# Another order of the steps in an attention and mixture-of-experts layer: values, visits, score steps, layer norm pieces and input transposes

### Which function is being tuned?

```python
x = L0_attn_x                                   # 8 x 512 x 256, float16
xn = _layernorm(x)                              # in float16
# attention: 16 heads of 16
Q, K, V = xn @ qw, xn @ kw, xn @ vw
Q, K = rope(Q), rope(K)
score = Q @ K.T / sqrt(256), causal mask, softmax in float32
attn = (weights @ V) merged @ ow
# experts: 16 routed (weights of the best 8, normalised) and one shared
scores = sigmoid(_l2norm(xn) @ _l2norm(gate_w).T); top_k(scores, 8) -> combine
y_e = (silu(xn @ w_gate[e]) * (xn @ w_up[e])) @ w_down[e]
out = x + attn + sum_e combine[:, e] * y_e + shared
```

### Which lines change?

The values of group 0 and 1 are spread between the score steps in 10 steps instead of 16, and the fills come one step sooner. The second visit of units 3 to 5 goes behind the second half of down. The transposes and evacuations that close the maxima, and the first score steps, come a unit sooner. One unit more has its silu wholly on ScalarE. The layer norm of b + 2 is cut in six pieces, in units 10 to 15; the two that scale it and take its norm stand in units 14 and 15. The transposes of the input of b + 2 go between the halves of the last down. Values of group 0 wait for one of the two output evictions, not both. No arithmetic is changed.

```diff
-VISITS = {(2, 0): (0, 0), (2, 1): (1, 0), (3, 1): (1, 1), (3, 2): (2, 0), (4, 1): (1, 2), (4, 2): (2, 1),
-          (5, 1): (1, 3), (5, 2): (2, 2), (6, 1): (0, 1), (6, 2): (3, 0), (7, 1): (0, 2), (7, 2): (3, 1),
-          (8, 1): (0, 3), (8, 2): (3, 2), (9, 1): (2, 3), (10, 1): (3, 3)}
+VISITS = {(2, 0): (0, 0), (2, 1): (1, 0), (3, 1): (1, 1), (3, 3): (2, 0), (4, 1): (1, 2), (4, 3): (2, 1),
+          (5, 1): (1, 3), (5, 3): (2, 2), (6, 1): (0, 1), (6, 2): (3, 0), (7, 1): (0, 2), (7, 2): (3, 1),
+          (8, 1): (0, 3), (8, 2): (3, 2), (9, 0): (2, 3), (9, 2): (3, 3)}
...
-STEPS = NG * NT
-SILU_UNITS = 10
+VALUES = [[(0, 0)], [(0, 1), (1, 0)], [(0, 2), (1, 1)], [(0, 3), (1, 2)], [(1, 3)], [(2, 0), (2, 1)], [(2, 2)], [(2, 3)],
+          [(3, 0), (3, 1)], [(3, 2), (3, 3)]]
+STEPS = len(VALUES)
+NVALUES = NG * NT
+VALUE_NO = {gj: k + 1 for k, gj in enumerate(gj for step in VALUES for gj in step)}
+SILU_UNITS = 11
+PIECES = 6
...
-    early = {0: ["xT"], 1: ["logits"], 2: ["qk0", "route"], 3: ["qk1", "rope0"], 4: ["qk2", "rope1"],
-             5: ["qk3", "rope2"], 6: ["v01", "rope3"], 8: ["cT"], 10: ["v23"]}
+    early = {0: ["logits"], 1: ["qk0", "route"], 2: ["qk1", "rope0"], 3: ["qk2", "rope1"], 4: ["qk3", "rope2"],
+             5: ["v01", "rope3"], 6: ["cT"], 7: ["v23"]}
...
-    for part in range(4):
-        gaps[11 + part, 2].append(f"ahead{part}")
+    for piece, where in enumerate(((10, 0), (10, 2), (11, 2), (12, 2), (14, 2), (15, 2))):
+        gaps[where].append(f"ahead{piece}")
     for k, where in enumerate(VISITS):
         gaps[where].append(k)
-    gaps[11, 1] += ["m01", "m23"]
+    gaps[10, 1] += ["m01", "m23"]
     for t in range(EARLY // 2):
-        gaps[12 + t, 1].append(f"quad{t}")
+        gaps[11 + t, 1].append(f"quad{t}")
...
-                sp.wait_ge(out_taken, 3 + 2 * b)
+                sp.wait_ge(out_taken, 4 + 2 * b)
...
-                    if ahead and e == 16:
+                    if ahead and e == 13:
                         root(b + 2)
                     if e < UNITS:
                         times_c(b, e)
+                    if more and 12 <= e <= UNITS:
+                        causal(b + 1, e - 12)
+                        if e == UNITS:
+                            causal(b + 1, e - 11)
                     if e >= 1:
                         low(b, e - 1)
-                    if more and 13 <= e < UNITS:
-                        causal(b + 1, e - 13)
                 if ahead:
                     inverse_norm(b + 2)
                 if more:
-                    for q in range(UNITS - 13, EARLY):
+                    for q in range(UNITS - 10, EARLY):
...
-            def body(b, more):
+            def body(b, more, ahead):
                 for k in range(STEPS):
-                    if k in (4, 8):
-                        take_oT(b, k // 4 - 1)
+                    if k in (4, 5, 8):
+                        take_oT(b, {4: 0, 5: 1, 8: 2}[k])
...
-                        if gap == 1 and 1 <= e <= UNITS:
+                        if gap == 1 and 1 <= e < UNITS or gap == 3 and e == UNITS:
                             high(b, e - 1)
                         if more:
                             for name in FILLS[e, gap]:
                                 task(b + 1, name)
+                if ahead:
+                    task(b + 2, "xT")
...
+            def scale(n, part):
+
                 k = LN_STEPS * n
                 if part == 0:
-                    for piece in range(4):
-                        centre(n, piece)
-                else:
                     dve.wait_ge(ln_pow, 2 * n + 1)
                     dve.reciprocal(rstd[:, :], std16[:, :]).then_inc(ln, 1)
                     dve.wait_ge(ln, k + 7)
                     for t in range(NT):
                         last = dve.tensor_scalar(xn[:, t, :], xn[:, t, :], rstd[:, t:t + 1], None, ALU.mult)
                     last.then_inc(xn_done, 1)
+                else:
...
-                    if k in (6, 10):
-                        normalise(b, k // 4 - 1)
+                    if k in (5, 6):
+                        normalise(b, k - 5)
...
-                                        centre(b + 2, int(name[5]))
+                                        piece = int(name[5])
+                                        if piece < 4:
+                                            centre(b + 2, piece)
+                                        else:
+                                            scale(b + 2, piece - 4)
...
-                    layernorm(b + 2, 1)
...
-            dve.memset(osb[:, 0, 0:1], 0.0).then_inc(out_taken, 1)
-            dve.wait_ge(out_taken, 1)
+            dve.memset(osb[:, 0, 0:1], 0.0).then_inc(out_taken, 2)
+            dve.wait_ge(out_taken, 2)
...
-                        pe.wait_ge(out_taken, 1 + 2 * b)
+                    if g < 2:
+                        pe.wait_ge(out_taken, 1 + g + 2 * b)
...
-                    values(b, k // NT, k % NT)
+                    for g, j in VALUES[k]:
+                        values(b, g, j)
                     if k < 8:
                         scores(b, EARLY // 2 + k)
-                    if k in (5, 9, 13):
-                        outputs_by_token(b, k // NT - 1)
+                    if k in (4, 5, 8):
+                        outputs_by_token(b, {4: 0, 5: 1, 8: 2}[k])
...
+                        if e == UNITS + LAG - 1 and gap == 2 and ahead:
+                            task(b + 2, "xT")
```

More of the change, by code:

```diff
@@ L75, in fill_tables @@
         gaps[where].append(name)
-    for part in range(4):
-        gaps[11 + part, 2].append(f"ahead{part}")
+    for piece, where in enumerate(((10, 0), (10, 2), (11, 2), (12, 2), (14, 2), (15, 2))):
+        gaps[where].append(f"ahead{piece}")
     for k, where in enumerate(VISITS):
         gaps[where].append(k)
-    gaps[11, 1] += ["m01", "m23"]
+    gaps[10, 1] += ["m01", "m23"]
     for t in range(EARLY // 2):
-        gaps[12 + t, 1].append(f"quad{t}")
+        gaps[11 + t, 1].append(f"quad{t}")
     return steps, gaps
 STEP_FILLS, FILLS = fill_tables()
-AHEAD = ["ahead0", "ahead1", "ahead2", "ahead3"]
-ALL_FILLS = ["ln0", "ln1"] + [name for names in STEP_FILLS for name in names] + [name for e in range(UNITS + LAG) for gap in range(4)
+AHEAD = [f"ahead{piece}" for piece in range(PIECES)]
+ALL_FILLS = ["ln0", "ln1", "xT"] + [name for names in STEP_FILLS for name in names] + [name for e in range(UNITS + LAG) for gap in range(4)
                                                                for name in FILLS[e, gap] if name not in AHEAD]
@@ L419, in task @@
                     if not isinstance(n, int) or n > 0:
-                        act.wait_ge(pv_done, STEPS * n)
+                        act.wait_ge(pv_done, NVALUES * n)
                     act.activation(vaug[:, :, :, 0:HD], v16[:, :, :].rearrange("p t (h d) -> p t h d", h=NH),
@@ L434, in exp_step @@
                 if g >= 2:
-                    act.wait_ge(pv_done, STEPS * b + NT * (g - 2) + j + 1)
+                    act.wait_ge(pv_done, NVALUES * b + VALUE_NO[g - 2, j])
                 act.activation(probs[:, g % 2, 2 * pr:2 * pr + 2, POFF[j]:POFF[j] + n], ps[:, 2 * pr:2 * pr + 2, 0:n],
@@ L439, in take_oT @@
             def take_oT(b, g):
-                act.wait_ge(pv_done, STEPS * b + NT * (g + 1))
+                act.wait_ge(pv_done, NVALUES * b + VALUE_NO[g, NT - 1])
                 if g >= 1:
@@ L471, in body @@
                             exp_step(b, EARLY + 2 * k + pr)
-                take_oT(b, NG - 2)
                 act.preload_act_table(ACT.Silu)
@@ L509, in _ @@
                     act.activation(gwT[:, 0, :, :], gate_ps[:, :, 0:E], ACT.Copy, scale=WS).then_inc(gate_hi, 1)
-            with act.Fori(0, B - 1) as b:
-                body(b, True)
-            body(B - 1, False)
+            task(1, "xT")
+            with act.Fori(0, B - 2) as b:
+                body(b, True, True)
+            body(B - 2, True, False)
+            body(B - 1, False, False)
         @block.vector
@@ L546, in centre @@
                     dve.tensor_scalar(vare16[:, :], var16[:, :], LN_EPS, None, ALU.add).then_inc(ln, 1)
-            def layernorm(n, part):
+            def scale(n, part):
                 k = LN_STEPS * n
                 if part == 0:
-                    for piece in range(4):
-                        centre(n, piece)
-                else:
                     dve.wait_ge(ln_pow, 2 * n + 1)
@@ L572, in layernorm @@
                     dve.tensor_tensor(ssq[:, :], sq2[:, :, 0], sq2[:, :, 1], ALU.add).then_inc(ln, 1)
+            def layernorm(n, part):
+                for piece in (range(4) if part == 0 else range(2)):
+                    (centre if part == 0 else scale)(n, piece)
             def logits(n):
@@ L681, in body @@
                     take_xnT(b + 1)
-                if ahead:
-                    layernorm(b + 2, 1)
                 dve.wait_ge(xres_in, 16 * (b + 1))
@@ L936, in _ @@
             pe.wait_ge(ow_ready, 1)
```

(8 more changed lines are left out.)

### Where does the old version spend its time?

One profiled execution on the slowest core, in us unless ns is written; L12 is line 12 of the kernel. 1 busy time (PEld: TensorE's weight loads), 2 busy tenths in 40 slices (PEclk: granted clock), 3 DMA queues, 4 the chain that ended last, 5 costly groups with the idle time before them and its releaser, 6 DMA issues.

```text
span 874.5 us, 17322 instructions
## 1 busy us (share of the span) xinstructions
PE 747.3 (85%) x6338; PEld 414.8 (47%) x6338; DVE 544.2 (62%) x942; ACT 479.4 (55%) x735; POOL 483.4 (55%) x562
## 2 busy tenths in 40 slices
PE   3645989879997899979898799978999798997997
PEld 1321555435564355534555355643555355552564
DVE  5781667765777657756677657776677557730333
ACT  2777724675265743667246752657426672475442
POOL 4258355754457445672557634574456735573575
PEclk9856999999999999999999999999999999996999
DMA  8504011210221111120112101110111201121000
GB/s 214 169 1 193 15 49 49 97 48 2 65 79 68 29 48 48 48 96 2 48 48 96 48 2 68 76 70 28 48 48 48 84 2 48 54 91 37 2 1 25
DMA packets 25482, 50.05 MB, mean 57 GB/s; under 512 B 2912, under 2 KB 19184, under 8 KB 21360
## 3 DMA queue, kind: packets, MB, share of 16 engines
q1 hardware_dynamic: 25456, 49.73, 17.0%
HBM read 45.27 MB, written 4.46 MB: 57 GB/s over the span
## 4 chain that ended last, share of the span: by engine, by line
PE 59%; DVE 18%; issue 10%; ACT 8%; POOL 4%; DVEq 0%; ACTq 0%; DMA 0%; POOLq 0%
PE psum L867 12%; PE psum L885 11%; PE psum L877 11%; PE psum L835 7%; DVE qkpad L609 7%; ACT probs L436 5%; PE psum L795 3%; DVE xn L558 3%; PE psum L798 3%; PE psum L781 3%; PE psum L820 2%; DVE xn L542 2%; PE psum L848 2%; PE psum L896 2%; DVE act L637 2%
## 5 line engine op out<-in xcount | busy, mean ns | idle before, releaser
L344 POOL TENSOR_TENSOR act<-act,cbc 128x512 f32<-128x512 f32 x136 | 172.4, 1268 | 277.9 <-DVE act L644 277.9
L609 DVE TENSOR_REDUCE qkpad<-psum 128x4 f16<-128x512 f32 (+3 forms) x128 | 190.3, 1493 | 60.4 <-PE psum L798 60.3
L885 PE MATMUL psum<-wd,hhi 128*128 128x256 f16 x1088 | 189.4, 274 | 1.3 <-POOL hlo L348 1.3
L436 ACT ACTIVATE probs<-psum 128x1024 f32<-128x1024 f32 (+3 forms) x256 | 166.0, 701 | 43.1 <-PE psum L820 42.2
L348 POOL TENSOR_TENSOR hlo<-act,hhi 128x512 f16<-128x512 f32 x136 | 157.4, 1157 | 0.0
L452 ACT ACTIVATE act<-psum 128x512 f32<-128x512 f32 x80 | 47.9, 598 | 197.2 <-PE psum L867 197.2
L885 PE MATMUL psum<-wd,hlo 128*128 128x256 f16 x544 | 148.3, 273 | 0.0
L867 PE MATMUL psum<-xnT,wg 128*128 128x512 f16 x544 | 139.8, 379 | 4.2 <-DVE act L637 4.1
L335 POOL TENSOR_SCALAR_AFFINE_SELECT probs<-probs 128x256 f32<-128x256 f32 x256 | 112.4, 463 | 54.6 <-ACT probs L436 53.6
L877 PE MATMUL psum<-xnT,wu 128*128 128x512 f16 x544 | 139.7, 379 | 0.0
L644 DVE SCALAR_TENSOR_TENSOR act<-psum,act 128x512 f32<-128x512 f32 x136 | 94.0, 691 | 48.0 <-PE psum L877 41.0
(11 more groups left out here) (105 smaller groups left out, 803.8 us busy)
## 6 DMA issues: line engine op xcount, KB each, us to landing
cbc<-c_scratch SPq DMA_DIRECT2D x32, 1024.0 KB, 4.7
out_y<-mT SPq DMA_DIRECT2D x16, 256.0 KB, 2.3
xn<-in_L_attn_x SPq DMA_DIRECT2D x8, 256.0 KB, 3.1
cbc<-in_L_ffn_w_down SPq DMA_DIRECT2D x1, 2048.0 KB, 9.9
xres<-in_L_attn_x SPq DMA_DIRECT2D x8, 256.0 KB, 2.8
c_scratch<-cT SPq DMA_DIRECT2D x8, 32.0 KB, 1.6
qkvw<-in_L_attn_qw SPq DMA_DIRECT2D x1, 128.0 KB, 2.5
qkvw<-in_L_attn_kw SPq DMA_DIRECT2D x1, 128.0 KB, 2.7
```

Source lines behind the costliest of these rows:

```text
L344: pool.tensor_tensor(a, a, cbc[:, e, :], ALU.mult).then_inc(h_done, 1)
L436: act.activation(probs[:, g % 2, 2 * pr:2 * pr + 2, POFF[j]:POFF[j] + n], ps[:, 2 * pr:2 * pr + 2, 0:n], ACT.Exp, scale=1.0 / 16.0).then_i ...
L609: dve.tensor_reduce(qkpad[:, i, 4 * g:4 * g + 4, HD], max_banks(n, k)[:, :, 0:P * (i + 1)], AX_X, ALU.max).then_inc(max_done, 1)
L885: last = mm(out_t[t], h[:, e % 4, tok], wd[:, part, e, :], start=False, stop=(e == UNITS - 1 and h is hlo), skip_group_check=True)
```

### How fast was the old version?

| | before |
|---|---|
| time, median of 3 (lowest to highest) | 879.51 us (875.09 to 880.91) |
| profiled execution: time / span | 876.3 us / 874.5 us |
| granted TensorE clock, mean | 0.958 |
| busy in the span: PE, DVE, ACT, POOL | 747.3, 544.2, 479.4, 483.4 us |
| experts stage, 408.7 to 486.5 us: PE, DVE, ACT, POOL busy | 70.69, 55.69, 39.18, 45.15 us |
| attention stage, 486.5 to 509.0 us: PE, DVE, ACT, POOL busy | 18.59, 13.75, 16.74, 11.46 us |
| mean exponential (line 436), row maximum (line 609) | 0.701, 1.493 us |

### What happened to the run time?

The edit hardly moved the run time (+0.39%).

The changed kernel takes 880.45 us (median of 20, 874.91 to 882.04), the kernel before 875.63 us (median of 20): a ratio of 1.0039, 95% interval 1.0023 to 1.0054. The forecast was 851, counted from the 879.5 us of the first three runs. The span grew from 874.5 to 879.5 us.

What follows compares the result with a forecast made beforehand. TensorE was taken to bound the kernel, with gaps of about 11 us per period; 1.6 + 1.5 + 1.0 - 1.0 + 1.0 = 4.1 us, times 7 is 29 us, from 879.5 to 851 us, range 836 to 867 (8 in 10).

Steps and rivals of the forecast that it cites:

- Visits: Second visits in units 3 to 5: row maximum wait covered by both down halves, 1.6 us per period won.
- Attention stage: Packing the values could win 3.5 us, but group 1's outputs need group 0 normalised; 1.0 us per period won.
- That leaves 1.0 us: Attention: routing and first normalisation come only some 1.7 us sooner, so 1.0 us of a possible 3.5 is won.
- Tail: Sooner score steps win perhaps 1.5 us; first values waiting for one eviction, and transposes lying there, win 1.0 us more.
- the way to the other side: Scaling pieces overload VectorE, group 1's outputs stall TensorE 3 us: two more microseconds lost than won per period, 893 us; slower 0.04.
- Units 9 to 16: Scaling of 3.67 us in unit 14 delays VectorE's silu half, ScalarE gets more work: 1.0 us per period lost.
- Score steps a unit sooner take perhaps 1.5 us of this: Tail: TensorE idles 0.67, 1.72, 1.01 and 1.05 us; earlier score steps win perhaps 1.5 us of it.

### Why was the prediction wrong?

A gain of 29 us was forecast (851 us, from 4.1 us in each of seven periods) and none came: 880.45 against 875.63 us. The main cause is that TensorE's list was packed past what VectorE can deliver, in three places, so that the waits that were taken out came back as waits for VectorE, one of them by way of GpSimd. TensorE's idle time in the fourth period was 11.0 us before (101.36 long, 90.32 busy) and 10.4 after (104.44, 94.04). The longest of the new waits is in the attention stage: TensorE stands 3.46 us at the output transposes of head group 1, which need group 0 normalised, and this normalisation is in VectorE's list behind routing and three ropes. Its granted clock is then 0.59 over 4 us. With routing alone one step earlier in the lists, the transposes unmoved, the wait fell to 0.24 us and the kernel took 848.36 us, 32 us less. The stretch that grew most is another one: units 9 to 15, by 3.07 us in each of the first six periods.

- **Visits, forecast 1.6 us less per period: right, measured 1.8.** The second visit of units 3 to 5 is covered by both halves of down, and the three units fell from 15.25 to 13.44 us. The terms were less exact than their difference: the idle time taken out was 0.72 us a unit in TensorE's timeline, not 1.0, and less of a wait stayed than was forecast. Made alone in the kernel before, this move gave 866.73 against 875.76 us.

- **Attention stage, forecast 1.0 us less: wrong, 0.77 more in the fourth period and 0.54 more in the mean of six.** The chain was read rightly: the first normalisation was forecast 1.7 us sooner against the start of the stage, and came 1.7 us sooner (17.1 us after the first values before, 15.3 after). The step that failed is "That leaves 1.0 us". TensorE's idle time in the stage did not fall, 3.90 us before and 4.18 after: waits for exponentials, 0.90 us the longest, were exchanged for the one of 3.46. And the forecast had no term for the clock. Over the 23.27 us of the stage it was 0.93, which is worth some 1.6 us; the 21.7 us that would be left are less than the 22.50 of before mainly because the logits, 0.5 us of TensorE, now come ahead of the first values, in the tail. With routing one step earlier the stage took 18.63 us, all of it at full clock. Moving the transposes two steps later instead left the stage at 20.02 us, since group 2 then waited 0.85 us for the same chain, and the kernel at 861.09 us.

- **Tail, forecast 1.5 + 1.0 us less: wrong, none in the mean of six periods.** The sooner score steps and the single eviction did shrink their waits (1.72 and 1.05 us became 0.67; 1.01 became 0.47). But the layer norm's last piece, 3.1 us of VectorE in unit 15, held silu and the product of unit 16 back. GpSimd's list has the weighting of unit 16 ahead of the low part of unit 15, so down of unit 15 waited 2.06 us for work that its own unit didn't need. In the fourth and sixth period the granted clock fell behind this wait, to 0.88 over the tail, which makes the 13.95 us of the fourth out of 12.39. With that piece one unit later the wait fell to 0.21 us, the tail to 10.72, and the kernel took 866.05 us. The step that failed is the sum: the forecast put a price on the piece that scales and left this one out. It named the load of both, about 9 us in two units, only as the way to the other side. The Trainium skill, "PSUM — Partial Sum Buffer", section "Engine vs sequencer instructions", says that the queues of ScalarE, VectorE and GpSimd are strictly first in, first out; the trace agrees: at 483.76 GpSimd weights unit 16, and the low part that down waits for comes only at 485.40.

- **Units 9 to 16, forecast 1.0 us more: too small, 3.07 us more in units 9 to 15.** In unit 9 two visits, each with a maximum over 384 or 512 columns, now stand where one stood, and TensorE waits 0.78 and 0.25 us for the maxima; the unit took 5.68 us instead of 3.73. Gates 13 and 14 (the first matmuls of these units) wait 0.29 and 1.10 us for VectorE's half of silu, the latter behind the centring, now in unit 12. The forecast had looked to ScalarE and to the scaling here, and had the maxima nowhere; the scaling took 3.06 us in unit 14, not 3.67, and gates 15 and 16 did not wait behind it. With visits, closing transposes, score steps and the switch from silu to tanh put back one unit (in a kernel with the two losses above already mended), these units fell from 28.85 to 25.70 us, the rest of the period grew by 0.86, and the kernel went from 845.90 to 830.00 us. So for "Score steps a unit sooner take perhaps 1.5 us of this" the runs show 0.86 us won in the tail and 3.15 lost in the units.

- **Not in the sum: the last sequence's attention stage.** It has no fills, and before it ran at a granted clock of 0.66; after, with two value groups between score steps, at 0.91. It fell from 24.77 to 18.84 us. This hides more than half of the 10.8 us that the first six periods grew by. It is in part luck: in the same order of steps this stage took 17.21 us at a clock of 1.00 with the layer norm piece one unit later.

Taken together, the mean of the first six periods: -1.82 + 3.07 - 0.01 + 0.54, and 0.03 elsewhere, = +1.8 us, against a forecast of -4.1; the tail missed by 2.5 us, units 9 to 15 by 2.1, the attention stage by 1.5. How often the clock falls behind a wait differs from period to period. In the second period both kernels had a mean clock of 0.983, and the change cost 0.6 us; in the fourth it was 1.000 before and 0.967 after, and the change cost 3.08. That each of the three losses is one of its own is shown by the runs: the first two undone together (transposes two steps later, piece one unit later) gave 845.90 us, close to the sum of the single gains, and the third another 15.9 us. With all three out, the rest of the change is worth 5.2% (830.00 against 875.76 us). Routing one step earlier was not tried in that kernel.

### What carries over to other kernels?

When filler work is packed into one engine's gaps, the end of each new slot has to be compared with when the engines that feed it can be done, in their own list order: a slot is too early if its input lies behind a long chain elsewhere, and it can be better to move the head of the chain forward (here one small exponential, 32 us) than to move the slot back (19 us). In a list that two units share, work of the later unit placed ahead of work of the earlier one makes the earlier wait for the later's inputs. Here a gap filled sooner was worth something only where the units that take the work in have slack on every engine, not on TensorE alone.

### What did the runs show of the hardware?

The same wait costs more or less by what the clock does behind it. In the kernel with the outputs two steps later, down of unit 15 waits 2.07 us in the first six periods. From the end of that wait to the first values it took 5.76 us in one period and 4.18 us in the next; the view by windows shows the granted clock as the last but two of the numbers:

```profile
377.13:381.31 4.18, 3.71 (x48) 3.26 (x49) 0.82 (x2) 1.02 (x1) 4.18 (x9) 1.00 0.00 0
275.93:281.69 5.76, 5.28 (x49) 4.26 (x49) 0.83 (x2) 1.02 (x1) 5.76 (x13) 0.70 0.00 0
```

In the second, matmuls of 256 columns start 0.21 us apart at the lower level (1.2 GHz) instead of 0.11 at the higher (2.4 GHz), for about 3 us: 1.6 us for the same work after the same wait. This fits the Trainium skill, "TensorE: Matmul & The Clock Gate", section "What's actually happening", by which the observation behind the gate runs freely and isn't started anew by a kernel, so that the moment of a change varies. The stage without fills is the other side of it. These are its windows, of the kernel before and of the changed one:

```profile
788.47:813.24 24.77, 20.70 (x172) 6.44 (x173) 2.05 (x6) 13.25 (x20) 6.43 (x16) 0.66 0.11 33
```

```profile
799.46:818.30 18.84, 15.90 (x173) 5.42 (x173) 2.54 (x7) 13.13 (x20) 7.22 (x19) 0.91 0.14 44
```

TensorE's instructions are the same in number, and TensorE stood for 4.1 us before and 2.9 after, in waits of up to 1.25 us before; the 4.8 us between the busy times is mostly the clock. What exactly lets it fall in one and not in the other was not isolated.

A small VectorE instruction took several times as long where GpSimd worked beside it. The layer norm's last piece has a product over 128x8 elements. Before, with GpSimd idle, it took 0.17 us; in unit 15 of the changed kernel, beside GpSimd's low part (480.82 to 481.98), it took 1.10, in each of the first six periods:

```profile
483.97 0.17 DVE L569 SCALAR_TENSOR_TENSOR sq<-msq,st 128x8 f32<-128x8 f32 x1
```

```profile
480.91 1.10 DVE L577 SCALAR_TENSOR_TENSOR sq<-msq,st 128x8 f32<-128x8 f32 x1
```

The whole piece took 2.0 us before and 3.1 after, so its new place also made it longer.
